# An eleventh early visit beside the last dispatch of a mixture of experts, and two GpSimd steps at other gathers

### Which function is being tuned?

```python
xn = _layernorm(x, axis=-1)
x = x + gnn(xn, weight, src, dst, edge_type_8, edge_weight) + mix(xn)     # per edge: a gathered message, summed at its target
xf = _layernorm(x, axis=-1)
top_w, top_i = jax.lax.top_k(xf @ Wg + bg, 2); top_w = softmax(top_w)
for e in range(8):
    h = gelu(xf @ W1[e] + b1[e])
    out = out + w_dense[:, e:e + 1] * (h @ W2[e] + b2[e])
x = x + out
```

### Which lines change?

Two steps (one visit) are added behind the 20: they have no edge groups, and stand on each engine behind the dispatch of tile 0. On TensorE the up matmuls of the first of them come between the last ranks and the total of the experts; on VectorE the counts come ahead of the second one's copies. The late loop has two tiles fewer if the plan's visits are full. The results of the late loop get a buffer of their own, and its weight sets are swapped, as the number of visits is odd. The scatters of the third dispatch come two groups of gathers later (group 59 instead of 57), and the power of the fifth dispatch four groups earlier (83 instead of 87).

```diff
+POST = 2
+ALL = STEPS + POST
+VISITS = ALL // VT
+SET_VISITS = ((VISITS + 1) // 2, VISITS // 2)
...
 def sent_group(d):
-    return KG + RB * (DISPATCH[d][2] + 3) + (5 if d == ROUND_D - 1 else SL + 1)
+    return KG + RB * (DISPATCH[d][2] + 3) + (7 if d == ROUND_D - 1 else SL + 1)
...
# GpSimd
                 for d in range(ROUND_D, EARLY_D):
-                    if q == window_group(d) + (3 if d == ROUND_D else SL - 1):
+                    if q == window_group(d) + 3:
                         deviation(d)
...
             pool.sem_inc(all_sent, 1)
-            add(STEPS - 1)
+            for n in range(STEPS - 1, ALL):
+                add(n)
...
# SyncE
-            for n in range(STEPS):
+            for n in range(ALL):
                 load_tile(sp.value_load(steprow[0:1, n // VT, n % VT:n % VT + 1], min_val=0, max_val=PAD_ROW), n, 0)
...
-            load_tile(PAD_ROW, STEPS, 0)
...
# ScalarE
+            for n in range(STEPS, ALL):
+                if n % VT == 0:
+                    act.load(e_reg, visite[0:1, n // VT:n // VT + 1])
+                    e = act.snap(e_reg, min_val=0, max_val=X - 1)
+                gelus(e, n, 0)
+                if n % VT == VT - 1:
+                    visit_done(n // VT)
...
# TensorE
-            pe.wait_ge(total_made, 1)
-            total(turn_bank)
+            for n in range(STEPS, ALL):
+                v = n // VT
+                w1, w2 = ew_sets[v % 2]
+                if n % VT == 0:
+                    pe.wait_ge(weights_loaded[v % 2], 32 * (v // 2 + 1))
+                up(n, w1, 0)
+                if n == STEPS:
+                    pe.wait_ge(total_made, 1)
+                    total(turn_bank)
+                if n + 1 < ALL:
+                    turn(n + 1, 0)
+                down(n, w2, 0)
+                if n % VT == VT - 1:
+                    weights_done(v % 2)
...
# VectorE
+            early_result(STEPS - 1, e)
+            dve.load(e_regs[STEPS // VT % 2], visite[0:1, STEPS // VT:STEPS // VT + 1])
+            e = dve.snap(e_regs[STEPS // VT % 2], min_val=0, max_val=X - 1)
+            dve.wait_ge(meta_ready[0], STEPS + (1 + ONE))
+            weight_chosen(ch_m, e, STEPS % 2)
             dve.wait_ge(total_done, 2)
...
-            early_result(STEPS - 1, e)
-            assert ch_m.n == STEPS * M_STEPS
+            for n in range(STEPS + 1, ALL):
+                turned(n, 0)
+                meta_kept(n, n % 2, 0)
+                early_result(n - 1, e)
+                dve.wait_ge(meta_ready[0], n + (1 + ONE))
+                weight_chosen(ch_m, e, n % 2)
+            early_result(ALL - 1, e)
+            assert ch_m.n == ALL * M_STEPS
```

More of the change, by code:

```diff
@@ L58 @@
 STEPS = (NG - EARLY) // BLK
-VISITS = STEPS // VT
+POST = 2
+ALL = STEPS + POST
+VISITS = ALL // VT
+SET_VISITS = ((VISITS + 1) // 2, VISITS // 2)
 RK = 2
@@ L92, in build @@
     assert X_CUTS[-1] == NT and (NT - 1) * P + LAST_ROWS >= N
-    assert NT % LG == 0 and SENT[EARLY_D] == NT - 1 and NT % 2 and NG % BLK == 0 and EARLY % BLK == 0 and STEPS % VT == 0
-    assert VISITS % 2 == 0 and NG % RK == 0 and SL % BLK == 0
+    assert NT % LG == 0 and SENT[EARLY_D] == NT - 1 and NT % 2 and NG % BLK == 0 and EARLY % BLK == 0 and STEPS % VT == 0 and POST % VT == 0
+    assert NG % RK == 0 and SL % BLK == 0
     ctx = ExitStack()
@@ L183, in build @@
         visitf = plans.take(3 * VISITS).rearrange("p (k n) -> p k n", k=3)
-        stepf = plans.take(STEPS).rearrange("p (n h) -> p n h", h=VT)
+        stepf = plans.take(ALL).rearrange("p (n h) -> p n h", h=VT)
         scratch = sb("scratch", [P, SCRATCH])
@@ L250, in build @@
         steprow = sb("steprow", [P, VISITS, VT], I32)
-        toki = sb("toki", [P, 2], I32)
+        toki = sb("toki", [P, 3], I32)
         after = Space(scratch[:, :], SCRATCH)
-        yo = after.take(2 * C).rearrange("p (b c) -> p b c", b=2)
+        yo = after.take(3 * C).rearrange("p (b c) -> p b c", b=3)
         xfT_after = after.take(LG * C).rearrange("p (j c n) -> p j c n", j=LG, c=CC)
@@ L452, in _ @@
             sp.wait_ge(all_sent, 1)
+            sp.wait_ge(tile_turned[0], ALL + ONE)
+            sp.wait_ge(meta_ready[0], ALL + ONE)
             k = sp.alloc_register("sp_tile")
@@ L574, in _ @@
             pool.sem_inc(all_sent, 1)
-            add(STEPS - 1)
+            for n in range(STEPS - 1, ALL):
+                add(n)
             pool.wait_ge(out_ready, 1)
-            pool.wait_ge(added[0], 16 * STEPS)
+            pool.wait_ge(added[0], 16 * ALL)
             k = pool.alloc_register("pool_tile")
@@ L588, in _ @@
                     pool.indirect_dma_start(
-                        out=out[:, :], out_offset=bass.IndirectOffsetOnAxis(ap=toki[:, 0:1], axis=0),
-                        in_=yo[:, 0, :], in_offset=None, compute_op=ALU.add).then_inc(added[1], 16)
+                        out=out[:, :], out_offset=bass.IndirectOffsetOnAxis(ap=toki[:, 2:3], axis=0),
+                        in_=yo[:, 2, :], in_offset=None, compute_op=ALU.add).then_inc(added[1], 16)
                     pool.wait_ge(added[1], 16 * n + 16)
@@ L761, in gelus, with visit_done @@
                        .then_inc(act_ready[seg], 1)
+            def visit_done(v):
+                act.wait_ge(weights_used[v % 2], v // 2 + 1)
+                if v + 2 < VISITS:
+                    early_weights(v + 2)
+                else:
+                    load_weights(v + 2 - VISITS, v % 2)
             for n in range(STEPS):
@@ L780, in _ @@
                 if n % VT == VT - 1:
[L782 to L786, removed]
+                    visit_done(v)
             act.activation(table_use[:, :], eps[:, :], ACT.Sqrt)
@@ L814, in _ @@
                     expert(visit * 2 + s, 1)
-                    act.wait_ge(weights_used[s], visit + (VISITS // 2 + 1))
-                    load_weights(visit * 2 + (2 + s), s)
+                    w = (VISITS + s) % 2
+                    act.wait_ge(weights_used[w], visit + (SET_VISITS[w] + 1))
+                    load_weights(visit * 2 + (2 + s), w)
             for s in range(2):
@@ L1107, in expert @@
                 pe.load(cnt, tilesi[0:1, bass.ds(e, 1)])
-                pe.wait_ge(weights_loaded[s], 32 * visit + (32 + 32 * (VISITS // 2)))
+                pe.wait_ge(weights_loaded[s], 32 * visit + (32 + 32 * SET_VISITS[s]))
                 alone(pe)
@@ L1139, in _ @@
                         rank(d)
-                turn(n + 1, 0)
+                if n + 1 < ALL:
+                    turn(n + 1, 0)
                 group(q + 1)
@@ L1164, in _ @@
                 ranks(turn_bank, 1)
-            pe.wait_ge(total_made, 1)
-            total(turn_bank)
+            for n in range(STEPS, ALL):
[7 more added lines that the diff above has]
+                    total(turn_bank)
+                if n + 1 < ALL:
+                    turn(n + 1, 0)
+                down(n, w2, 0)
+                if n % VT == VT - 1:
+                    weights_done(v % 2)
             pe.wait_ge(counts_ready, 3)
-            pe.wait_ge(tileT_ready[0], STEPS + 1)
-            pe.wait_ge(result_ready[0], STEPS + ONE)
+            pe.wait_ge(tileT_ready[0], ALL)
             pe.reg_mov(k, 0)
             turn(0, 1)
+            pe.wait_ge(result_ready[0], ALL + ONE)
             with pe.Fori(0, X // 2) as visit:
-                expert(visit * 2, 0, visit)
-                expert(visit * 2 + 1, 1, visit)
+                for s in range(2):
+                    expert(visit * 2 + s, (VISITS + s) % 2, visit)
         @block.vector
@@ L1706, in _ @@
                 edges(q + 1)
-                turned(n + 1, 0)
-                meta_kept(n + 1, (n + 1) % 2, 0)
+                if n + 1 < ALL:
+                    turned(n + 1, 0)
+                    meta_kept(n + 1, (n + 1) % 2, 0)
                 for d in range(ROUND_D, EARLY_D):
@@ L1767, in expert @@
                     n = dve.snap(k, min_val=0, max_val=X * NT)
-                    ch = Chain(dve, dve_m, n * M_STEPS + STEPS * M_STEPS)
+                    ch = Chain(dve, dve_m, n * M_STEPS + ALL * M_STEPS)
                     dve.wait_ge(meta_ready[1], n + (1 + ONE))
@@ L1775, in expert @@
                     dve.wait_ge(tile_added, n + ONE)
-                    ch.link(dve.tensor_copy(toki[:, 0:1], meta[:, 0, TOK - C:TOK - C + 1]))
+                    ch.link(dve.tensor_copy(toki[:, 2:3], meta[:, 0, TOK - C:TOK - C + 1]))
                     meta_kept(n + 1, 0, 1)
@@ L1780, in expert @@
                                               eb2[:, bass.ds(e, 1), :].rearrange("p o c -> p (o c)"), ALU.add))
-                    ch.link(dve.tensor_scalar(yo[:, 0, :], yt, wsel[:, 2:3], None, ALU.mult))
+                    ch.link(dve.tensor_scalar(yo[:, 2, :], yt, wsel[:, 2:3], None, ALU.mult))
                     alone(dve)
```

### Where does the old version spend its time?

How to read it: one execution, slowest core, us unless ns; L and a number is a source line. 1 busy time by engine, 2 the same in 40 slices (tenths; PEclk the granted TensorE clock), 3 DMA queues, 4 the chain that set the end, 5 groups by cost and what they waited for, 6 DMA issues and landing times.

```text
span 1003.0 us, 19468 instructions
## 1 busy us (share of the span) xinstructions
PE 837.3 (83%) x4838; PEld 721.1 (72%) x4839; DVE 512.6 (51%) x1824; ACT 329.8 (33%) x751; POOL 558.3 (56%) x586
## 2 busy tenths in 40 slices
PE   5887899778776777678999988999289999999994
PEld 3444677657565665567888877888179888999994
DVE  5674344788888788765455453464222222222231
ACT  3443222244442444123222222222233334334341
POOL 5343777777777776767777777777311112112121
PEclk9998999998998998878999998999689999999998
DMA  8977633333434343364666675666514443524221
GB/s 303 360 313 302 215 116 106 107 102 104 131 101 131 97 126 95 102 250 141 195 195 198 192 216 184 194 193 197 174 27 121 116 117 83 156 39 116 37 37 21
DMA packets 57507, 150.75 MB, mean 150 GB/s; under 512 B 11511, under 2 KB 34551, under 8 KB 49432
## 3 DMA queue, kind: packets, MB, share of 16 engines
q0 software_dynamic: 29120, 65.45, 25.0%
q1 hardware_dynamic: 22352, 44.64, 12.5%
q10 hardware_dynamic: 5960, 39.80, 10.6%
HBM read 105.70 MB, written 44.15 MB: 149 GB/s over the span
## 4 chain that ended last, share of the span: by engine, by line
PE 53%; DVE 17%; issue 9%; DVEq 5%; DMA 4%; POOL 4%; ACT 3%; ACTq 2%; SPq 1%; POOLq 0%
PE banks L1097 17%; PE banks L1089 16%; PE banks L888 9%; PE banks L845 3%; DVE oh L1322 3%; POOL ys L541 3%; PE banks L913 2%; DVE scratch L1390 2%; DVE scratch L1416 2%; ACT ys L616 2%; DVEq L1308 1%; PE banks L1076 1%; PE banks L835 1%; DVEq L1315 1%; DVE scratch L1425 1%
## 5 line engine op out<-in xcount | busy, mean ns | idle before, releaser
L541 POOL DMA_INDIRECT ys<-rel_messages,idx x392 | 378.8, 966 | 136.2 <-issue 127.7
L759 ACT ACTIVATE ys<-banks,eb1T 128x128 f32<-128x128 f32 x432 | 155.2, 367 | 331.6 <-PE banks L1089 299.4
L888 PE MATMUL banks<-ys,oh 128*128 128x256 f32 x784 | 206.1, 410 | 40.3 <-DVE oh L1322 40.3
L888 PEld LDWEIGHTS banks<-ys,oh 128*128 128x128 f32 x784 | 153.9, 206 | 73.0 <-issue 52.8
L588 POOL DMA_INDIRECT out<-scratch,toki x34 | 52.9, 1556 | 215.6 <-DVEq L1783 215.6
L1322 DVE TENSOR_SCALAR oh<-iota,dstf,ew 128x128 f32 x392 | 110.9, 360 | 36.7 <-issue 12.3
L1089 PE MATMUL banks<-ys,xnT 128*128 128x128 f32 x896 | 113.2, 286 | 11.7 <-ACT ys L759 10.4
L1089 PEld LDWEIGHTS banks<-ys,xnT 128*128 128x128 f32 x896 | 110.0, 201 | 15.0 <-ACT ys L759 11.9
L1089 PE MATMUL banks<-ys,xn 128*128 128x128 f32 x832 | 100.0, 277 | 6.3 <-ACT ys L759 6.3
L1089 PEld LDWEIGHTS banks<-ys,xn 128*128 128x128 f32 x832 | 96.9, 192 | 8.7 <-ACT ys L759 7.8
L1097 PE MATMUL banks<-xnT,ys 128*128 128x256 f32 x448 | 101.3, 379 | 0.0
(11 more groups left out here) (237 smaller groups left out, 948.8 us busy)
## 6 DMA issues: line engine op xcount, KB each, us to landing
rel_messages<-ys SPq DMA_DIRECT2D x24, 1024.0 KB, 5.0
xnT<-in_ew ACTq DMA_DIRECT2D x18, 1024.0 KB
xn<-in_ew ACTq DMA_DIRECT2D x18, 1024.0 KB, 7.2
ys<-expert_rows SPq DMA_DIRECT2D x56, 132.0 KB
ys<-rel_messages,idx POOLq DMA_INDIRECT x392
out<-acc SPq DMA_DIRECT2D x4, 640.0 KB, 3.8
acc<-in_x SPq DMA_DIRECT2D x1, 1280.0 KB, 11.8
expert_rows<-padrows SPq DMA_DIRECT2D x9, 132.0 KB, 1.8
```

The source lines that it names most:

```text
L541: pool.indirect_dma_start(out=ring[:, q % SL, j, :], out_offset=None, in_=y_dram[:, :], in_offset=bass.IndirectOffsetOnAxis(ap=idx[:, c:c ...
L759: act.activation(h[:, m, :], up_banks[m % UB][:, m // UB * P:m // UB * P + P], ACT.Gelu, bias=eb1T[:, bass.ds(e, 1), m:m + 1].rearrange("p ...
L888: mm = pe.matmul(banks[:, bass.ds(p % 2, 1), 0:C], oh[:, k % 2, j, :], ring[:, slot, j, :] if isinstance(slot, int) else ring[:, bass.ds(s ...
```

### How fast was the old version?

| | before |
|---|---|
| median of 3 runs | 1004.0 us |
| the profiled execution: its time, its span | 1004.71 us, 1003.0 us |
| TensorE / VectorE / ScalarE / GpSimd busy | 83% / 51% / 33% / 56% |
| gathers (L541) | 392, 966 ns each |
| rows scattered by the five dispatches (L521) | 48, 981 ns each |
| results added, early (L531) and late (L588) | 20 and 34 |
| TensorE busy in 700-725 and 725-750 us, granted clock | 7.31 us at 0.67, 17.95 us at 0.78 |
| the 32 up matmuls of the first and of a later late tile (L1089) | 5.27 us, 3.73 us |

### What was expected?

The order of things, not one engine, was taken to bound the kernel where the change acts. Visit -13, power -6.8 and scatters +4.3 summed to -15.5 us, about 988.5 us; predicted 989 us, range 983 to 997.

### What happened to the run time?

The edit saved 1.2% of the run time.

The changed kernel took 990.87 us (median of 4 runs, 987.57 to 997.18) against 1004.3 us for the kernel before (median of 4 runs here, 996.28 to 1005.01): a ratio of 0.9881, 95% interval 0.9841 to 0.992. The profiled execution took 990.7 us with a span of 988.6 us, 14.4 us less than before.

A forecast was written before the change was run, and what follows sets the result against it.

The forecast's parts named there:

- Two tiles fewer in the late loop, -14.5 us: Late loop, TensorE busy: the new visit takes two tiles of one 7.25 us period each out of it, -14.5 us.
- The first new up phase delays the experts' total by 3 us: Ahead of the total: about 5.3 us at low clock, less 2.45 us of wait covered, so counts come some 3 us later.
- The late loop starts warm, -1.5 us: Start of the late loop: TensorE is warm, its first up phase takes 3.73 instead of 5.27 us, -1.5 us.
- The wait for the fifth dispatch's power goes, -6.8 us: Fifth dispatch: power four groups earlier removes a 3.99 us stand of ScalarE and TensorE and some 2.8 us of low clock.
- The later scatters cost 4.3 us: Third dispatch: eight gathers stand ahead, scatters start some 4.3 us later, and the first early step hangs on them, +4.3 us.
- the lead of GpSimd buys nothing: GpSimd: its gain of lead brings no time, since gathers were already ahead of their use.
- -13: The visit's terms together: two late tiles fewer and the warm start, against the later counts, about -13 us.

### Why was the prediction right in its sum, and wrong in two of its steps?

**The main cause is the extra visit.** With both moves on GpSimd and without the visit the kernel took 1000.84 us, a ratio of 0.9998 (0.9973 to 1.0022) to the kernel before; with the visit and without the moves 993.96 us, a ratio of 0.9902 (0.9869 to 0.9936); the whole change has 0.9881. In the traces the stretch from the down phase of the last step with edge groups (step 19, counted from 0) to the end fell from 302.67 us to 293.32 us, by 9.35 of the 14.40 us between the two spans. In all six kernels with the visit it was 6.7 to 11.3 us shorter than before.

**Two tiles fewer in the late loop, -14.5 us: right.** The loop's period is 7.25 us. From the second late tile's up phase to the end it took 1003.0 - 741.51 = 261.49 us before and 988.6 - 741.87 = 246.73 us after, 14.76 us less; in the other five kernels with the visit it was 246.56 to 246.72 us.

**The first new up phase delays the experts' total by 3 us: right.** From the last early down phase to the total it is 17.55 us before (700.33 to 717.88) and 19.91 us after (695.28 to 715.19), 2.4 us more.

**The late loop starts warm, -1.5 us: wrong, in its sign.** From the total to the second late up phase it takes 3.05 us more, 26.68 instead of 23.63 us. The prediction had left out the second expert's weights. An early visit uses their buffer until TensorE has done the extra tiles, so their 2 x 1024 KB leave at 726.4 us, just when the loads of the first late tiles do, and not at 704 us as before. One of the two loads, of 132 KB each, is stretched: to 5.28 us for the first tile in the changed kernel (2.15 us before), and where the first got through in 2.1 to 2.7 us, the second took 6.74 to 8.76 us. With the weights held until both tiles had landed, the two loads took 2.24 and 3.63 us; but ScalarE, held up by it, then kept TensorE waiting 4.49 us and the kernel took 994.18 us, so the runs show what stretches the load and no way to get that time back. By the Trainium skill (DMA: Bandwidth & Descriptors, Queues, rings and completion order) the DMA engines round-robin between the queue rows they have work for, a packet at a time. The traces agree that the tile's load and the weights, issued by two engines, share what moves them: from 729 to 733 us, with both under way, the DMA engines were 96% busy and moved 395 GB/s. How much the load is stretched is taken from the runs. The wait of 4.70 us that this made for TensorE also cost it its clock: the first late up phase took 5.95 us, 5.27 us before. In three kernels whose first load got through ahead of the weights the idle time ahead of the tile was 1.12 to 1.41 us and the up phase took 3.83 us: there the new tiles did end about when the first late tile landed, and the start was warm as forecast, but the second tile's wait of 3.12 to 4.26 us took it back.

**The wait for the fifth dispatch's power goes, -6.8 us: right in size, but the power's move isn't the only cause.** The prediction had ScalarE stand 3.99 us; that is TensorE's wait, and ScalarE's own, for the power, was 9.99 us:

```profile
618.53 1.70 ACT L685 ACTIVATE dispatch<-dispatch 128x256 f32<-128x256 f32 x4 [9.99 <-POOL dispatch L515]
```

Between step 11 and step 19 the changed kernel gained 6.24 us. Earlier power alone does give that, as forecast, but so do the later scatters alone: with the power back at group 87 and the scatters at 59 the stretch took 94.58 us, with the scatters back at 57 and the power at 83 it took 94.55 us, with both changed 94.59 us, and only with neither 101.12 us (100.83 us before). GpSimd does its work in program order: the power's input was there at 586.94 us, and it was done at 617.28 us, behind the gathers. Either the power moves ahead of 16 gathers, or GpSimd fills its 5.99 us of waiting for the scatters' slots with gathers and is that much earlier everywhere behind (the power of the old place at 611.13 instead of 617.28 us), and either is enough for TensorE. For ScalarE they differ: with the power's move it doesn't wait, with the scatters' move alone it still waits 5.85 us, and TensorE hardly notices it (3.88 us for the up phase, 3.73 us in the changed kernel).

**The later scatters cost 4.3 us, and the lead of GpSimd buys nothing: the size is too high, the second half is wrong.** They start 4.4 us later, counted from the last gather of group 57 (11.35 us instead of 6.94). The first early tile is transposed 2.6 us later (32.7 to 33.1 us behind that gather in the five kernels with the later scatters, 29.9 to 30.5 us in the three without), since its load then took 2.27 instead of 3.75 us (2.1 to 2.8 us in the five, 3.3 to 3.9 us in the three). While it ran, the DMA engines moved 142 to 161 GB/s in the five and 195 to 266 GB/s in the three; that the other traffic made the difference is likely, but no run shows it by itself. And the lead alone removes the wait at the power, as above. Beside the power's move, though, it buys nothing more (94.59 against 94.55 us).

**The sum**: -13 - 6.8 + 4.3 = -15.5 us was forecast, 988.5 us. Measured were -13.4 us by the medians and -14.4 us by the two spans. The visit gave 9.35 instead of 13 us, and the misses of the scatters' cost and of what the executions differ by ahead of step 11 (1.19 us lost in place of 4.3) made up for most of that. That the sum came within some 2 us is in part luck: two misses of over 3 us each stood against each other.

**What stays open.** By the traces the two moves together are worth 6.2 - 2.6 = about 3.6 us; the timed runs of the moves alone say 0.9973 at best, 2.7 us, and the ratios with the visit, 0.9902 without the moves and 0.9881 with them, put them at some 2 us. TensorE's wait was seen in both profiled executions of kernels without either move, but runs without a profile can't be asked for it. And no kernel was tried that had the visit with the second expert's weights loaded at a moment that disturbs neither a tile's load nor ScalarE.

### What carries over to other kernels?

Work that is put into an idle gap also keeps its buffers longer: ask which load now starts when the gap ends, and which small load on the critical path it meets. An engine that works in program order can be freed of a late step by moving it ahead, or by filling a wait anywhere in front of it; if a change does both, try each alone before you credit one. A wait added on one engine to spare a load is a step in that engine's own chain, and must be put where the engine would idle anyway.

### What did the runs show of the hardware that was not expected?

- 2 x 1024 KB on ScalarE's DMA queue stretched a load of 132 KB on SyncE's queue from 2.15 to between 5.28 and 8.76 us. It depended on a few tenths of a microsecond which of two loads in a row was hit: with the weights issued 0.65 us behind the first load it was that one, with 1.0 to 1.1 us it was the second.
- TensorE's full clock outlived idle times of 1.12, 1.34 and 1.41 us ahead of the first late tile (the up phase 3.83 us) but not one of 1.78 us (5.46 us), nor those of 3.99 and 4.70 us (20 matmuls in 4.64 us, 32 in 5.95 us). The length of one idle time doesn't settle it: with the power back at its old gathers TensorE idled 3.12 us ahead of the second late tile, and the down phase behind it took the 3.62 us of full clock (granted clock 1.00 from 725 to 741 us). In the changed kernel the granted clock was 1.00 from 725 to 729 us, 0.63 to 733 and 0.52 to 737 us. The Trainium skill (Trainium Architecture — The Big Picture, The five engines, in one table) has TensorE at 1.2 GHz when cold and at 2.4 GHz once it has been kept busy; the granted clock of about half in that stretch agrees.
- From the down phase of the last step with edge groups to the end, two executions of different kernels without the visit took 302.67 and 302.71 us, while whole runs of one kernel differ by 10 us: marks inside a trace tell parts of a microsecond where a median of ten runs tells some three.
